# All of V computed token by token ahead of the attention passes, in an attention-and-experts kernel

### What does this kernel compute?

```python
# x: (2, 512, 512); 32 query heads in 8 groups of 4
xn = layernorm(x)
q, k, v = xn @ wq.T, xn @ wk.T, xn @ wv.T          # by heads of 128
s = (q @ k.T) / sqrt(128); s = where(j <= i and i - j < 64, s, -inf)
attn = (softmax(s) @ v) @ wo.T
logits = xn @ W_gate + b_gate; top_idx = top_k(logits, 2)
ffn = mean over the two of relu(xn @ W_e[e] + b_e[e])
return x + attn + ffn
```

### What was edited?

V of all eight groups is computed ahead of the passes, with tokens on partitions: the activation tile is the stationary operand and 512 columns (four heads) of V weights are the moving one, 16 products in all. The V weights are loaded in four chunks, v0 to v3, into buffers that the expert and output weights use later; VectorE splits v1 and v3, GpSimd v0 and v2. The two halves of V are stored to DRAM (8 MB) and read back for each group by six DMAs per batch entry, shifted copies included. The V item, its transposition and the SBUF-to-SBUF shifts are gone. The LayerNorm of the prelude goes in groups of two, two and four tiles in place of four and four. The reciprocals of the softmax row sums are written into a PSUM bank (`p_pt`) in place of SBUF. The items of the passes are placed anew.

```diff
-ITEM = [("k", 0), ("v", 0), ("t", 0), ("q", 0), ("q", 1), ("q", 2), ("q", 3)]
+ITEM = [("k", 0), ("q", 0), ("q", 1), ("q", 2), ("q", 3)]
-ITEMS = {0: [(1, 2), (1, 3)], 1: [(1, 4), (1, 5)], 3: [(1, 6)],
-         5: [(2, 0), (2, 1)], 6: [(2, 2), (2, 3)], 7: [(2, 4)], 8: [(2, 5), (2, 6)], 9: [(3, 0), (3, 1)]}
+ITEMS = {0: [(1, 0), (1, 1)], 1: [(1, 2), (1, 3)], 3: [(1, 4)],
+         5: [(2, 0)], 6: [(2, 1)], 8: [(2, 2), (2, 3)], 9: [(2, 4)]}
+LN_GROUPS = [(0, 2), (2, 4), (4, 8)]
+NV = 2 * T
+V_ORDER = [(0, 0), (1, 0), (0, 1), (1, 1)] + [(t, h) for t in range(2, T) for h in range(2)]
+VS = 4
...
-        rinv = sb("rinv", [P, 4])
+        rinv = p_pt[:, 0:4]
...
+            def v_store(n):
+                t, h = V_ORDER[n]
+                sp.wait_ge(v_out, n + 1)
+                for part in range(2):
+                    sp.dma_start(v_rows[part, t * P:(t + 1) * P, h * 512:(h + 1) * 512],
+                                 F(v_new[part])[:, n % VS, :]).then_inc(v_kept[n % VS], 16)
+            def v_load(g, b):
+                rows = v_rows[:, b * NTOK:(b + 1) * NTOK, bass.ds(g * HD, HD)].rearrange("h (c p) d -> p h c d", p=P)
+                dst = F(v_both)[:, b, :, :, :, :]
+                for h in range(2):
+                    sp.dma_start(dst[:, h, :, 1, :], rows[:, h, :, :]).then_inc(v_in[b], 16)
+                    sp.dma_start(dst[W:P, h, :, 0, :], rows[0:W, h, :, :]).then_inc(v_in[b], 16)
+                    sp.dma_start(dst[0:W, h, 1:TB, 0, :], rows[W:P, h, 0:TB - 1, :]).then_inc(v_in[b], 16)
...
             sp.wait_ge(consts, 1)
-            shift_v(0, 0)
+            for b in range(NB):
+                for s in range(VS):
+                    sp.wait_ge(v_kept[s], 32 * (NV // VS) * (b + 1) // NB)
+                v_load(0, b)
             sp.wait_ge(routed, 1)
...
-                    if name == "e1a":
-                        shift_v(g, 1)
                 if not last:
-                    shift_v(g, 2)
+                    for b in range(NB):
+                        sp.wait_ge(o_mm, unit(g, (b + 1) * TB))
+                        v_load(g + 1, b)
...
+            def v_hi_half(n):
+                act.wait_ge(v_mm, n + 1)
+                if n >= VS:
+                    act.wait_ge(v_kept[n % VS], 32 * (n // VS))
+                nc.scalar.copy(v_new[0][:, n % VS, :], p_item[n % 2][:, :]).then_inc(v_hi, 1)
...
+            def v_lo_half(n):
+                dve.wait_ge(v_hi, n + 1)
+                nc.vector.tensor_tensor(v_new[1][:, n % VS, :], p_item[n % 2][:, :], F(v_new[0])[:, n % VS, :],
+                                        ALU.subtract).then_inc(v_out, 1)
+            def w_lo(c):
+                dve.wait_ge(v_whole, pre_count(f"v{c}"))
+                nc.vector.tensor_tensor(v_slice(w_v[c // 2][1], c), staged(f"v{c}"), F(v_slice(w_v[c // 2][0], c)),
+                                        ALU.subtract).then_inc(v_split, 1)
...
+                        dve.wait_ge(pt_lo, unit(g, s))
                         dve.wait_ge(p_exp, unit(g, s + 1))
-                        nc.vector.reciprocal(rinv[:, :], rsum[:, s % 2, :]).then_inc(p_inv, 1)
+                        nc.vector.reciprocal(rinv, rsum[:, s % 2, :]).then_inc(p_inv, 1)
                         dve.wait_ge(p_inv, unit(g, s + 1))
-                        nc.vector.tensor_tensor(pr[:, s % 2, :, :], pr[:, s % 2, :, :], over(rinv[:, :], 4, KW),
+                        nc.vector.tensor_tensor(pr[:, s % 2, :, :], pr[:, s % 2, :, :], over(rinv, 4, KW),
                                                 ALU.mult).then_inc(p_norm, 1)
...
+            def values(n):
+                t, h = V_ORDER[n]
+                pe.wait_ge(ln_lo, t + 1)
+                if t == 0:
+                    pe.wait_ge(w_split, pre_count(f"v{2 * h}"))
+                    pe.wait_ge(v_split, pre_count(f"v{2 * h + 1}"))
+                if n >= 2:
+                    pe.wait_ge(v_out, n - 1)
+                product(p_item[n % 2][:, :], [(cut(xT, A, k, slice(t * P, (t + 1) * P)), cut(w_v[h], A, k, A))
+                                              for k in range(KC)]).then_inc(v_mm, 1)
```

More of the change, by code:

```diff
@@ L67, in split_count, with pre_count, pre_arrived @@
     return NF + g * NC + chunks_of(last).index(name) + 1
+def pre_count(name):
+    mine = [c for c in PRE if (c in VEC) == (name in VEC)]
+    return mine.index(name) + 1
+def pre_arrived(name):
+    return 16 * sum(SLOT[c] == SLOT[name] for c in PRE[:PRE.index(name) + 1])
 def arrived(g, name, last=False):
     slot = SLOT[name]
-    ahead = sum(SLOT[c] == slot for c in FIRST)
+    ahead = sum(SLOT[c] == slot for c in PRE)
     a_pass = sum(SLOT[c] == slot for c in CHUNKS)
@@ L117, in build @@
         qT = pair("qT", [P, NB, NQ, HG, QB])
+        w_v = w_e, w_o
+        v_new = [h[:, 1, :, :, :].rearrange("p j h q -> p (j h q)").rearrange("p (s n) -> p s n", s=VS) for h in qT]
         ring_all = sb("ring", [P, 2 * 4 * KS + 2 * DM])
@@ L206, in build @@
         tiles_done, lanes_done, table_mm, table_done = sem("tiles_done"), sem("lanes_done"), sem("table_mm"), sem("table_done")
-        v_shifted = sem("v_shifted")
+        v_mm, v_hi, v_out = sem("v_mm"), sem("v_hi"), sem("v_out")
+        v_kept = [sem(f"v_kept{i}") for i in range(VS)]
+        v_in = [sem("v_in0"), sem("v_in1")]
         item_mm, item_hi, item_out = sem("item_mm"), sem("item_hi"), sem("item_out")
@@ L241, in _, with slot_of @@
         def _(sp):
-            att = {"kv": lambda g: wkv[g, :, :], "q0": lambda g: wq[g, :, 0:1024], "q1": lambda g: wq[g, :, 1024:2048],
+            att = {"k": lambda g: wkv[g, :, 0:KC * HD],
+                   "q0": lambda g: wq[g, :, 0:1024], "q1": lambda g: wq[g, :, 1024:2048],
                    "o0": lambda g: wo[g, :, 0:1024], "o1": lambda g: wo[g, :, 1024:2048]}
-            for t in range(T):
+            def slot_of(name):
+                return stage[:, SLOT[name], 0:KC * HD] if name == "k" else stage[:, SLOT[name], :]
@@ L253, in _ @@
             sp.wait_ge(cleared, 1)
             sp.dma_start(xn_rows[ROWS:ROWS + P, :], y[:, :]).then_inc(pad_kept, 16)
[L255 to L267, removed]
+            xn_store(0)
@@ new lines, in _ @@
+            xn_store(1)
+            xn_store(2)
+            xn_store(3)
+            pre_load("q1", w_split, pre_count("v0"))
+            pre_load("k", w_split, pre_count("v2"))
+            pre_load("q0", v_split, pre_count("v3"))
+            for n in range(4):
+                v_store(n)
+            xn_store(4)
+            xn_store(5)
+            v_store(4)
+            v_store(5)
+            xn_store(6)
+            xn_store(7)
+            for n in range(6, NV):
+                v_store(n)
@@ L334, in _, with lo, held @@
                                     pattern=[[-1, P]], channel_multiplier=1).then_inc(ident_made, 1)
-            nc.gpsimd.memset(y[:, :], 0.0)
+            nc.gpsimd.memset(y[:, :], 0.0).then_inc(cleared, 1)
+            carried = [0]
+            halves = {"k": [h[:, :, :].rearrange("p k m -> p (k m)") for h in w_k]}
+            for c in range(4):
+                halves[f"v{c}"] = [v_slice(h, c) for h in w_v[c // 2]]
+            for n in range(2):
+                halves[f"q{n}"] = [h[:, 2 * n:2 * n + 2, :, :].rearrange("p a k m -> p (a k m)") for h in w_q]
+                halves[f"o{n}"] = [h[:, 2 * n:2 * n + 2, :].rearrange("p k m -> p (k m)") for h in w_o]
+                for c in range(MP):
+                    halves[f"e{c}{'ab'[n]}"] = [h[:, 2 * n:2 * n + 2, :].rearrange("p k m -> p (k m)") for h in w_e]
+            def lo(name, count):
+                pool.wait_ge(w_hi, count)
+                hi_ap, lo_ap = halves[name]
+                nc.gpsimd.tensor_tensor(lo_ap, staged(name), F(hi_ap), ALU.subtract).then_inc(w_split, 1)
+            def held():
+                carried[0] = carried[0] % (3 * MP) + 1
+                n = carried[0]
+                nc.gpsimd.tensor_tensor(carry[:, n:n + 1], iota_e[:, 0:1], iota_e[:, 0:1], ALU.add)
+            for name in ("v0", "v2"):
+                lo(name, pre_count(name))
             iota(lane[:, :], [[0, 1]], 0, 1)
@@ L356, in _ @@
             nc.gpsimd.tensor_tensor(carry[:, 0:1], iota_e[:, 0:1], iota_e[:, 0:1], ALU.add).then_inc(consts, 1)
[L357 to L384, removed]
             link(nc.gpsimd.memset(mask[:, :, :], 0.0))
@@ L460, in _ @@
                 act.sem_inc(signal, FREE)
-            hi_of = {"kv": w_kv[0][:, :, :, :].rearrange("p a k m -> p (a k m)")}
+            hi_of = {"k": w_k[0][:, :, :].rearrange("p k m -> p (k m)")}
+            for c in range(4):
+                hi_of[f"v{c}"] = v_slice(w_v[c // 2][0], c)
             for n in range(2):
@@ L497, in x_hi_half @@
                                p_ln[t % 4][:, :].rearrange("p (k c) -> p k c", k=KC)).then_inc(ln_hi, 1)
[L501 to L514, removed]
             def logits_out(h):
@@ L518, in logits_out @@
```

(147 more changed lines are left out.)

113 lines of the change are left out of this document (65 added, 48 removed).

### Where does the old version spend its time?

One profiled execution on the slowest core, in us unless ns is written; L12 is line 12 of the kernel. 1 busy time (PEld: TensorE's weight loads), 2 busy tenths in 40 slices (PEclk: granted clock), 3 DMA queues, 4 the chain that ended last, 5 costly groups with the idle time before them and its releaser, 6 DMA issues.

```text
span 701.8 us, 11244 instructions
## 1 busy us (share of the span) xinstructions
PE 678.2 (97%) x3650; PEld 577.0 (82%) x3650; DVE 475.7 (68%) x778; ACT 340.7 (49%) x888; POOL 309.9 (44%) x280
## 2 busy tenths in 40 slices
PE   6898999999999999999999999999999999999995
PEld 6677888888888888888888878888888888888884
DVE  6777876378854878357773787537884487835884
ACT  3326564366534673256532565436743466425542
POOL 6427560257522382235802566024742248224515
PEclk8999999999999999999999999999999999999999
DMA  7526534246161462534424452424616145353234
GB/s 284 202 82 191 142 85 152 55 86 194 30 181 33 98 189 51 170 67 116 127 86 120 86 152 72 150 55 86 205 21 190 33 98 178 68 152 74 44 82 173
DMA packets 42015, 81.75 MB, mean 116 GB/s; under 512 B 4496, under 2 KB 18832, under 8 KB 42000
## 3 DMA queue, kind: packets, MB, share of 16 engines
q1 hardware_dynamic: 36224, 67.14, 32.6%
q0 software_dynamic: 5776, 14.42, 10.1%
HBM read 61.36 MB, written 12.85 MB: 106 GB/s over the span
## 4 chain that ended last, share of the span: by engine, by line
PE 71%; DVE 12%; ACT 10%; issue 6%; DMA 1%; SPq 0%; ACTq 0%; DVEq 0%
PE p_item L848 30%; PE p_out L1015 13%; PE p_y L848 7%; PE p_out L1019 6%; ACT ring L558 5%; PE p_o L848 4%; DVE ring L817 4%; PE p_pt L987 4%; PE p_scores L974 3%; ACT w_e_hi L471 2%; PE p_scores L976 2%; DVE qT_lo L617 1%; ACT w_o_hi L471 1%; PE p_item L872 1%; DMA acc<-in_x 1%
## 5 line engine op out<-in xcount | busy, mean ns | idle before, releaser
L370 POOL TENSOR_TENSOR w_e_lo<-stage,w_e_hi 128x1024 fp32r<-128x1024 f32 x46 | 117.8, 2767 | 87.7 <-ACT w_e_hi L471 87.6
L558 ACT ACTIVATE ring<-ring,nmax 128x96 f32<-128x96 f32 x256 | 93.1, 368 | 61.3 <-DVE nmax L796 61.2
L376 POOL TENSOR_TENSOR carry<-iota_e 128x1 f32<-128x1 f32 x69 | 23.5, 341 | 208.0 <-ACT y L578 203.7
L817 DVE TENSOR_TENSOR ring<-ring,rinv 128x384 f32<-128x384 f32 x64 | 110.1, 1720 | 2.2
L848 PE MATMUL p_item<-xT_hi,w_q_hi 128*128 128x512 f32 x256 | 105.1, 411 | 0.0
L1015 PE MATMUL p_out<-w_o_hi,oT_hi 128*128 128x512 f32 x256 | 102.3, 400 | 0.8 <-ACT oT_hi L571 0.8
L848 PE MATMUL p_item<-xT_hi,w_q_lo 128*128 128x512 f32 x256 | 100.6, 393 | 0.0
L848 PE MATMUL p_item<-xT_lo,w_q_hi 128*128 128x512 f32 x256 | 100.3, 392 | 0.0
L1015 PE MATMUL p_out<-w_o_lo,oT_hi 128*128 128x512 f32 x256 | 100.0, 391 | 0.0
L571 ACT CAST oT_hi<-p_o 128x512 fp32r<-128x512 f32 x64 | 37.5, 587 | 104.8 <-PE p_o L848 104.1
L617 DVE TENSOR_TENSOR qT_lo<-p_item,qT_hi 128x512 fp32r<-128x512 f32 x64 | 43.2, 685 | 48.1 <-ACT qT_hi L483 48.1
(11 more groups left out here) (164 smaller groups left out, 1538.3 us busy)
## 6 DMA issues: line engine op xcount, KB each, us to landing
stage<-in_we SPq DMA_DIRECT2D x46, 512.0 KB, 5.1
stage<-in_wq SPq DMA_DIRECT2D x16, 512.0 KB, 5.2
stage<-in_wo SPq DMA_DIRECT2D x16, 512.0 KB, 5.1
be_b<-in_be SPq DMA_DIRECT2D x23, 256.0 KB, 3.7
stage<-in_wkv SPq DMA_DIRECT2D x8, 512.0 KB, 4.7
v<-v SPq DMA_DIRECT2D x16, 256.0 KB, 5.3
v<-v SPq DMA_DIRECT2D x32, 96.0 KB, 5.5
y_rows<-y POOLq DMA_DIRECT2D x3, 768.0 KB, 6.3
```

The lines of the kernel that those rows point to most:

```text
L370: nc.gpsimd.tensor_tensor(lo_ap, stage[:, SLOT[name], :], F(hi_ap), ALU.subtract).then_inc(w_split, 1)
L558: e = nc.scalar.activation(pr[:, s % 2, c, :], pr[:, s % 2, c, :], ACT.Exp, bias=nmax[:, s % 2, c:c + 1], scale=1.0, accum_out=rsum[:, s % ...
L817: nc.vector.tensor_tensor(pr[:, s % 2, :, :], pr[:, s % 2, :, :], over(rinv[:, :], 4, KW), ALU.mult).then_inc(p_norm, 1)
```

### How long did it take before?

| what | value |
|---|---|
| time, median of 3 runs | 704.79 us (704.79 to 705.6) |
| the profiled execution: its own time | 703.54 us |
| the profiled execution: span of the trace | 701.8 us |
| TensorE matmuls busy | 678.2 us (97%) |
| TensorE weight loads busy (overlap the matmuls) | 577.0 us (82%) |
| VectorE busy | 475.7 us (68%) |
| ScalarE busy | 340.7 us (49%) |
| GpSimd busy | 309.9 us (44%) |

### What was predicted before the run?

The prediction took TensorE to bound the kernel and summed 704.8 - 7 (transpositions) - 5 (reciprocals) + 3 (start) + 2 (boundary) = 697.8 us. It forecast 697.5 us, range 687 to 708.

### What happened to the run time?

Faster: a run takes 2.7% less time than it did.

The changed kernel took 684.59 us (median of 4 runs, 683.35 to 685.63) against 704.79 us for the kernel before on the same chip: 0.9725 of it, 95% interval 0.9705 to 0.9744. The profiled execution after took 685.63 us; its span is 683.7 us, 18.1 us less than the 701.8 us before.

What follows compares the result with a forecast made beforehand.

Steps and rivals of the forecast that it cites:

- VectorE's multiplication by the reciprocals: In the passes: VectorE held up while GpSimd splits weights; of TensorE's 8.7 us waiting, 5 us come back with reciprocals in PSUM.
- The transposition of V: In the passes: 16 transpositions of V, 0.44 us each on the chain, are removed from TensorE, 7.0 us less.
- The start: Ahead of the passes: more waits between LayerNorm, copies of V and products on two PSUM banks, perhaps 3 us more.
- The pass boundary: Between passes: six V loads delay the next first expert chunk, eating ScalarE's slack; about 0.3 us a pass, 2 us in all.
- The strongest way to slower: Late chunk holds ScalarE 2 us each pass, start 6 us longer, nothing back from reciprocals: 713 us; chance of slower 0.20.

### Why was the prediction wrong?

The direction was right and the size was not: 704.79 us became 684.59 us, 0.9725 of it (0.9705 to 0.9744), where 697.5 us (687 to 708 us) had been forecast. The main cause of the gain is the smallest line of the diff, the reciprocals of the row sums in PSUM: put alone into the kernel before, they took it from 703.03 to 687.74 us (0.9785, 0.9766 to 0.9803).

The step that failed is the size of that term. The prediction said that TensorE had waited 8.7 us for VectorE's multiplication by the reciprocals, and counted 5 us of it back. The mechanism was as it put it: that multiplication, 0.557 us when undisturbed, took 1.30 to 4.67 us in the 32 of 64 instances that began beside a long GpSimd instruction (31 of them a weight split), and with the reciprocals in PSUM it takes 0.553 to 0.557 us in all of them. But with the reciprocals moved alone the eight passes got shorter by 16.1 us, not 5. Three things make up the difference from the 8.7 us of idle time. Counted from start to start of TensorE's instructions, the gaps ahead of the transposition of the probabilities went from 11.5 to 1.1 us: the records of matmuls overlap (390 ns long, 227 ns apart), so each wait looks shorter than it is. A hold-up of 4.19 us in the first pass was followed by 3.41 us at 1.2 GHz, which cost some 1.5 us more and is gone too. The rest, about 4 us, is in gaps of about 0.2 us and less, some 2 us of it before and between the PV products (probabilities times V), that the row of idle time does not show.

The other terms of the change, in spans of the traces (701.8 to 683.7 us):

- The transposition of V, 7.0 us: right. The sum of TensorE's work at its densest spacing is 7.0 us smaller. The trace has 14 more products ahead of the passes where the prediction had about 13; as many fewer are in them, so the sum does not change.
- The start, 3 us longer by the prediction: it lost 3.3 us of idle time. The sum had no term for the LayerNorm in groups of two tiles, which let the first product start at 13.70 in place of 17.32 us. With the LayerNorm back in groups of four, the first product came at 17.79 us and the kernel took 688.45 us. Part of the 3.3 us is chance: the same start as in the kernel before took 52.47 us in its trace, with 6.83 us at 1.2 GHz, and 51.08 us in the trace with the reciprocals moved alone, with 3.41 us.
- The pass boundary, 2 us by the prediction, because V loads delay the next pass's first expert chunk: 0. The chunk is late and ScalarE waits for it, 9.2 us in all, but TensorE has other work meanwhile; with the V loads of the second batch entry moved away from the boundary the kernel took 684.45 us, no different. With six more loads at that place it took 720.0 us, 35 us more, so the room there is not large.
- A term that was not seen: the V products were not only work in the passes, they filled TensorE's waits. With them gone and the rest placed anew (step 7 of a pass has no product now) TensorE waits once in each pass, ahead of the transposition of step 8, for the multiplication: 0.94 us a pass, 6.6 us in seven. With one product of step 8 moved ahead of that transposition the wait is gone (75.17 in place of 76.10 us a pass, 678.17 us). That ate most of what V moved ahead brought by itself: next to the trace of the kernel before with the reciprocals in PSUM, the changed kernel's span is 1.9 us shorter, by 7.0 us for the transpositions and 1.9 us at the start, less 6.6 us for these waits and 0.4 us after the last matmul.
- The stretch after the last matmul grew by 1.6 us (4.98 to 6.62 us). The traces show why, though no run tried it: GpSimd's eight additions at the end start 50.4 us into the last pass before and after, while TensorE's last pass is 2.0 us shorter; they end 0.65 us after the last matmul before and 2.29 us after it now. In both kernels the span ends 4.33 us after them.

Together: 7.0 + 16.1 - 6.6 + 3.3 - 1.6 = 18.2 us, the difference of the two spans within rounding. The prediction's terms came to 7.0 us. It was short by 11.1 us for the reciprocals, 6.3 us for the start and 2.0 us for the boundary; the 8.2 us of new waits and of the longer end, which it did not have, hid part of that. The medians lie 20.2 us apart; single runs of the changed kernel differ by 2.3 us.

The strongest way to slower, 713 us "with nothing back from the reciprocals", named the right condition, but not what it costs. Its price was an expert chunk that holds ScalarE for 2 us in each pass and a start longer by 6 us (over seven boundaries these add up to 718 us, not 713). V moved ahead with the reciprocals left in SBUF took 726.6 us, 3.4% more than the kernel before, with ScalarE waiting 8.3 us for expert chunks in all and a start of 84.78 us, no longer than the changed kernel's 86.42. The hold-ups meet passes with one product fewer to hide them, TensorE waits 29.2 us for the multiplication, and each of seven passes has 3.41 us at 1.2 GHz. One Q product moved from step 6 to step 5 of that kernel brought it to 710.51 us, which shows that the missing filler was the main cause of the slowdown, though 6 us of it are left; with the V transfers of the passes left out it still took 721.7 us.

### What carries over to other kernels?

When an instruction's mean is three times its least duration, split its instances by what other engines did at their start before costing it; here a four-column operand moved to PSUM was worth 15 us. On the bounding engine, a product that is moved elsewhere may have been what hid another engine's delay, so look in each step for what runs while that delay lasts, and count gaps from start to start, since the row of idle time had 8.7 us where the passes lost 16.1 us. Look also at what other engines do at the end: here GpSimd's additions kept 1.6 us of what TensorE gained. Moving one independent product ahead of the one wait that was left gave 6 us beyond the change (678.17 us, and 677.1 us with a later V load, which is no clear difference).

### What did the runs show of the hardware?

- A VectorE multiplication with both tensor inputs in SBUF that began beside a long GpSimd instruction on SBUF data ended 0.41 to 0.43 us after a GpSimd instruction's end, in all 32 such instances of the kernel before. Where a second weight split followed at once (8 instances) that was the end of the second: 4.64 us beside two splits of together 5.30 us. Where a one-column instruction (7) or another addition (1) followed at once, it was the end of the first; why is not shown. The Trainium skill, page "SBUF — State Buffer", section "SBUF: two separate sides", calls the shared pair an exclusive lock, which whichever instruction starts first gets for the whole instruction while the other blocks. The 4.64 us agree that VectorE is held, and go beyond it in that VectorE waited for GpSimd's next instruction as well.
- Cut into quarters, GpSimd's splits let VectorE in sooner most of the time (mean 1099 in place of 1678 ns, and 703.66 in place of 726.6 us), but nine of 64 multiplications still took 2.9 to 6.2 us, across four or more quarters.
- In the kernel with V moved ahead and the reciprocals in SBUF, TensorE waited 2.2 us (from start to start, beyond the usual spacing) ahead of one transposition in each of seven passes, and from about the end of that wait on its granted clock was at 1.2 GHz for 3.41 us; with one product moved so that this wait was gone, it stayed at 2.4 GHz in these passes.
